# Expert feed-forward of one transformer block: group inputs from a 96-row fp32r stack, and one weight transposition bank per slot

## The diff under test

The group inputs become fp32r matmuls. For each group the 8 softmax columns and the 8 mask-up columns are laid in a stack of 12 blocks of 8 rows, 96 in all, of which three hold the high-low combinations (softmax high, low, high against mask-up high, high, low); the other nine blocks are zero on the softmax's side. `muT` and `softz` are now per group, made by 32 and 16 transpositions in `route`. The mask-up rows are loaded at the end of the load queue of the mixer's projections. The three down banks of a group are transposed in its own turn, the eight gate and up banks of the next group in the rest of that turn, each between half inner tiles or between pieces of the output, one at a time. The loops over the turns are written out.

```diff
@@ mixer_projections, sync
+            for c in range(MC):
+                sp.dma_start(keep.mu[:, c], io["L0_ffn_mask_up_w"][:, c * P:(c + 1) * P, :].rearrange("g p i -> p g i")).then_inc(keep.mu_in, 16)
@@ route
+        sst = p.sb("group_softmax_stack", [P, QT * FG, SR, GS], F32R)
+        mst = p.sb("mask_up_stack", [P, MC * FG + 3, 3, GS], F32R)
@@ route, scalar
-            act.wait_ge(s["muT_ps"], 1)
-            act.activation(keep.muT[0:E, :], ps_g[3][0:E, :], ACT.Copy).then_inc(keep.muT_ready, 1)
+            act.wait_ge(keep.mu_in, 16 * MC)
+            for part in range(2):
+                act.activation(mst[:, 0:MC * FG, part, :], mu[:].rearrange("p c g i -> p (c g) i"), ACT.Copy).then_inc(s["muh_ready"], 1)
+            for g in range(FG):
+                act.wait_ge(s["muT_ps"], g + 1)
+                act.activation(keep.muT[:, g, :], ps_g[2 + g % 2][0:SK, :], ACT.Copy).then_inc(keep.muT_ready, 1)
             steps(first, 2)
...
-            steps(first, NT)
+            act.wait_ge(s["softh_ready"], 1)
+            act.activation(sst[:, :, 2, :], two_part(sst[:, :, 0, :]), ACT.Copy).then_inc(s["softl_ready"], 1)
+            for n in (0, 2):
+                act.wait_ge(s["softT_ps"], n + 1)
+                act.activation(keep.softz[:, 2 * n:2 * n + 2, :], ps_s[n][0:SK, :].rearrange("p (g l) -> p g l", g=2), ACT.Copy).then_inc(keep.softz_ready, 1)
@@ route, vector
-            for g in range(FG):
-                dve.tensor_scalar(keep.softz[0:E, g * LQ:(g + 1) * LQ], softT[:], gmask[:, g:g + 1], None, ALU.mult).then_inc(keep.softz_ready, 1)
-            steps(first, NT)
+            dve.tensor_tensor(sst[:, :, 1, :], soft[:], two_part(sst[:, :, 0, :]), ALU.subtract).then_inc(s["softl_ready"], 1)
+            for n in (1, 3):
+                dve.wait_ge(s["softT_ps"], n + 1)
+                dve.tensor_copy(keep.softz[:, 2 * n:2 * n + 2, :], ps_s[n][0:SK, :].rearrange("p (g l) -> p g l", g=2)).then_inc(keep.softz_ready, 1)
@@ route, tensor
+            for g in range(FG):
+                if g >= 2:
+                    pe.wait_ge(keep.muT_ready, g - 1)
+                for c in range(MC):
+                    at = (c * FG + g) * 3 * GS
+                    last = pe.transpose(ps_g[2 + g % 2][0:SK, c * P:(c + 1) * P], two_part(mst_all[:, at:at + SK]), keep.ident[:])
+                last.then_inc(s["muT_ps"], 1)
...
+            for n in range(4):
+                for g in (2 * n, 2 * n + 1):
+                    for t in range(QT):
+                        col, at = (g - 2 * n) * LQ + t * P, (t * FG + g) * SK
+                        last = pe.transpose(ps_s[n][0:SK, col:col + P], two_part(sst_all[:, at:at + SK]), keep.ident[:])
+                last.then_inc(s["softT_ps"], 1)
@@ experts, vector
+            for g in range(FG):
+                more = g + 1 < FG
+                ahead = low_parts(dve, keep, g + 1, 1 - g % 2, 0, 2 * MC) if more else iter(())
+                steps(down, 1)
+                gated(g, 0)
+                steps(down, 2)
+                gated(g, 1)
+                steps(ahead, 2)
+                gated(g, 2)
+                steps(ahead, 1)
                 if more:
                     inputs(g + 1)
+                steps(ahead, 2)
+                add_output(g, 0)
+                steps(ahead, 2)
+                add_output(g, 1)
+                steps(ahead, 1)
+                down = low_parts(dve, keep, g + 1, 1 - g % 2, 2 * MC, NT)
@@ experts, tensor
                 for c in range(MC):
-                    last = pe.matmul(ps_x[:, c, :], keep.muT[:, c * P:(c + 1) * P], keep.softz[:, bass.ts(g, LQ)], start=True, stop=True)
+                    last = pe.matmul(ps_x[:, c, :], keep.muT[:, g, c * P:(c + 1) * P], keep.softz[:, g, :], start=True, stop=True)
...
+            for g in range(FG):
+                banks_at = iter([down, down, down, ahead, ahead, ahead])
                 pe.wait_ge(s["xl_ready"], g + 1)
                 for i in range(FT):
+                    gate_up(g, i, 0)
+                    steps(next(banks_at), 1)
+                    gate_up(g, i, 1).then_inc(s["gu_ps"], 1)
+                    steps(next(banks_at), 1)
                 if more:
                     inputs(g + 1)
+                steps(ahead, 1)
+                pe.wait_ge(s["wt_lo"], (g + 1) * NT)
                 for t in range(QT):
+                    output(g, t, range(FT - 1), False)
+                    steps(ahead, 1)
+                    output(g, t, (FT - 1,), True)
+                    steps(ahead, 1)
@@ declare_experts
+    keep.muT = f.sb("mask_up_rows_T", [SK, FG, DM], F32R)
+    keep.softz = f.sb("group_softmax_rows", [SK, FG, LQ], F32R)
```

More of the change, by code:

```diff
@@ L1592, in route @@
         gwT = p.sb("gate_T", [P, MC, E])
-        mu = p.sb("mask_up_rows", [P, MC, FG, GS])
+        mu = keep.mu
         idx = p.sb("expert_index", [E, E], I32)
@@ L1610, in route @@
         gsum = p.sb("group_sum", [P, QT * FG])
-        gmask = p.sb("group_rows", [E, FG])
-        softT = p.sb("group_softmax_T", [E, LQ])
+        sst = p.sb("group_softmax_stack", [P, QT * FG, SR, GS], F32R)
+        mst = p.sb("mask_up_stack", [P, MC * FG + 3, 3, GS], F32R)
         ps_h = [p.ps(f"ps_h{i}", [P, DM]) for i in range(2)]
         ps_g = [p.ps(f"ps_gt{i}", [P, DM]) for i in range(4)]
-        names = ("gw_in mu_in idx_in pool_c masks row_ready var_h rstd_h hn_ready hT_ps hT_ready gwT_ps gwT_ready lg_ps lgm_ready "
-                 "exp_ready we_ready weT_ps weT_ready pick_ready flat_ps fsub_ready fexp_ready soft_ready softT_ps softT_ready muT_ps "
-                 "softz_ready zero_ready")
+        ps_s = [ps_h[0], ps_h[1], ps_g[0], ps_g[1]]
+        mst_all = mst[:].rearrange("p n k i -> p (n k i)")
+        sst_all = sst[:].rearrange("p n k i -> p (n k i)")
+        names = ("gw_in idx_in pool_c row_ready var_h rstd_h hn_ready hT_ps hT_ready gwT_ps gwT_ready lg_ps lgm_ready "
+                 "exp_ready we_ready weT_ps weT_ready pick_ready flat_ps fsub_ready fexp_ready softh_ready softl_ready "
+                 "softT_ps muh_ready mul_ready muT_ps zero_ready")
         s = {n: p.sem("r_" + n) for n in names.split()}
@@ L1623, in _ @@
             sp.dma_start(gw[:], io["L0_ffn_gate_w"]).then_inc(s["gw_in"], 16)
-            for c in range(MC):
-                sp.dma_start(mu[:, c], io["L0_ffn_mask_up_w"][:, c * P:(c + 1) * P, :].rearrange("g p i -> p g i")).then_inc(s["mu_in"], 16)
             sp.dma_start(idx[:], io["L0_ffn_inv_map"].rearrange("a b -> (a b)").partition_broadcast(E)).then_inc(s["idx_in"], 16)
@@ L1630, in _ @@
             link = p.chain(pool, "r_pool_chain")
+            pool.memset(two_part(mst[:, MC * FG:, :, :]), 0.0).then_inc(s["zero_ready"], 1)
+            pool.memset(two_part(sst[:, :, 3:, :]), 0.0).then_inc(s["zero_ready"], 1)
             pool.memset(mhalf[:], -0.5).then_inc(s["pool_c"], 1)
@@ L1636, in _ @@
             pool.tensor_copy(rowf[:], row[:]).then_inc(s["row_ready"], 1)
[L1637 to L1646, removed]
         @block.scalar
         def _(act):
-            first = high_parts(act, keep, 0, 0)
+            first = high_parts(act, keep, 0, 0, 0, 2 * MC)
             act.wait_ge(s["gwT_ps"], 1)
             act.activation(gwT[:], ps_g[0][:, 0:MC * E].rearrange("p (c e) -> p c e", c=MC), ACT.Copy).then_inc(s["gwT_ready"], 1)
-            act.wait_ge(s["muT_ps"], 1)
-            act.activation(keep.muT[0:E, :], ps_g[3][0:E, :], ACT.Copy).then_inc(keep.muT_ready, 1)
+            act.wait_ge(keep.mu_in, 16 * MC)
[4 more added lines that the diff above has]
+                act.activation(keep.muT[:, g, :], ps_g[2 + g % 2][0:SK, :], ACT.Copy).then_inc(keep.muT_ready, 1)
             steps(first, 2)
@@ L1672, in _ @@
             link = p.chain(dve, "r_dve_chain")
-            first = low_parts(dve, keep, 0, 0)
+            first = low_parts(dve, keep, 0, 0, 0, 2 * MC)
             dve.wait_ge(keep.x2_ready, QT)
@@ L1678, in _ @@
             dve.tensor_scalar(hr[:], aggr[:, :, 1], 1e-5, None, ALU.add).then_inc(s["var_h"], 1)
+            dve.wait_ge(s["muh_ready"], 1)
+            dve.tensor_tensor(mst[:, 0:MC * FG, 2, :], mu[:].rearrange("p c g i -> p (c g) i"), two_part(mst[:, 0:MC * FG, 0, :]), ALU.subtract).then_inc(s["mul_ready"], 1)
             dve.wait_ge(s["rstd_h"], 1)
@@ L1717, in _ @@
             link(dve.reciprocal(gsum[:], gsum[:]))
[L1718 to L1723, removed]
-            for g in range(FG):
-                dve.tensor_scalar(keep.softz[0:E, g * LQ:(g + 1) * LQ], softT[:], gmask[:, g:g + 1], None, ALU.mult).then_inc(keep.softz_ready, 1)
-            steps(first, NT)
-            dve.wait_ge(s["zero_ready"], 1)
+            dve.tensor_tensor(sst[:, :, 0, :], soft[:], bc(gsum[:], 2, GS), ALU.mult).then_inc(s["softh_ready"], 1)
+            link(dve.tensor_tensor(soft[:], soft[:], bc(gsum[:], 2, GS), ALU.mult))
+            dve.wait_ge(s["softh_ready"], 1)
```

(176 more changed lines are left out.)

## The program it belongs to

```python
scores = softmax(x @ gate_w.T)                     # x: layer-normed, 256 x 512
topk_w, topk_idx = top_k(scores, 8)
w_e = zeros((N, 64)).at[arange(N)[:, None], topk_idx].add(topk_w)
flat = w_e[:, inv_map]                             # N x 8 groups x 8
scalar = flat.sum(-1)
soft = softmax(where(flat == 0, NEG_INF, flat), axis=-1)
xg = x[:, None, :] + einsum('ngi,ghi->ngh', soft, mask_up_w)
g = einsum('ngh,gih->ngi', xg, gate_proj_w)
u = einsum('ngh,gih->ngi', xg, up_proj_w)
a = silu(g) * u
d = einsum('ngi,ghi->ngh', a, down_proj_w)
y = einsum('ng,ngh->nh', scalar, d)
```

## Where the time went without the edit

| quantity | value |
|---|---|
| time, median of 3 | 906.72 us (904.33 to 908.07) |
| span of the profiled execution | 901.2 us |
| TensorE matmul busy | 746.3 us (83%) |
| VectorE busy | 569.3 us (63%) |
| ScalarE busy | 368.5 us (41%) |
| `route`, first to last work | 711.1 to 739.1 us |
| `group_softmax_rows`, eight VectorE copies in `route` | 2.19 us from 732.76 |
| one turn of `experts` | 806.04 to 825.39 us |
| last turn and the output | 883.18 us to the end |

### Profiler output for the unedited kernel

The page is one execution under the profiler, slowest core; times in us unless marked ns, Lnnn a source line. Parts: engine busy times, 40 slices in busy tenths (PEclk is TensorE's granted clock), DMA queues, the critical chain, the costliest instruction groups (busy, mean ns, idle before and its releaser), DMA issues. The chain is left out here.

```text
span 901.2 us, 15416 instructions
## 1 busy us (share of the span) xinstructions
PE 746.3 (83%) x5193; PEld 540.5 (60%) x5193; DVE 569.3 (63%) x1242; ACT 368.5 (41%) x694; POOL 187.3 (21%) x169
## 2 busy tenths in 40 slices
PE   3758749998999889799979999557969658999997
PEld 2347625775557755457745554256835447888886
DVE  3863975689856887366896661327673356766664
ACT  2241614455654555344555555014533123334330
POOL 2011513312343123232224445003000200000000
PEclk9877957998999988699989999768989769999999
DMA  9620144211552114532017520122560112443300
GB/s 310 225 82 31 36 99 100 58 30 36 147 155 56 31 36 112 147 76 56 21 36 223 149 53 1 31 44 71 175 192 1 14 38 85 132 132 97 96 1 24
DMA packets 47308, 77.48 MB, mean 86 GB/s; under 512 B 15024, under 2 KB 27328, under 8 KB 47008
## 3 DMA queue, kind: packets, MB, share of 16 engines
q1 hardware_dynamic: 45328, 73.78, 29.4%
q10 hardware_dynamic: 1904, 2.74, 0.9%
HBM read 39.80 MB, written 5.24 MB: 50 GB/s over the span
## 5 line engine op out<-in xcount | busy, mean ns | idle before, releaser
L846 DVE TENSOR_REDUCE row_max<-ps_m 128x1 f32<-128x512 f32 (+1 forms) x256 | 167.6, 682 | 86.2 <-PE ps_m L944 86.2
L686 POOL TENSOR_TENSOR probs_pair_sum<-probs 128x512 f32<-128x512 f32 x112 | 142.6, 1280 | 304.1 <-PE ps_o L988 185.5
L746 ACT ACTIVATE probs<-ps_e 128x512 f32<-128x512 f32 x240 | 140.6, 598 | 123.3 <-PE ps_e L961 112.2
L944 PE MATMUL ps_m<-k_stack,q_group 96*128 96x512 f32 (+1 forms) x256 | 116.6, 478 | 14.6 <-DVE row_max L846 8.2
L961 PEld LDWEIGHTS ps_e<-q_group,k_stack 98*128 98x128 f32 (+1 forms) x512 | 92.9, 202 | 56.0 <-issue 40.3
L961 PE MATMUL ps_e<-q_group,k_stack 98*128 98x256 f32 (+1 forms) x512 | 114.1, 313 | 6.7 <-issue 4.4
L975 PE MATMUL ps_o<-probs,v 128*32 128x256 f32 (+1 forms) x1024 | 96.2, 415 | 0.2 <-ACT probs L750 0.2
L923 PE MATMUL ps_kv<-w_group,ctx_T_hi 128*128 128x256 f32 x448 | 83.8, 289 | 10.7 <-ACT v_new L703 8.3
L944 PEld LDWEIGHTS ps_m<-k_stack,q_group 96*128 96x128 f32 x256 | 50.3, 205 | 54.7 <-DVE row_max L846 34.1
L923 PEld LDWEIGHTS ps_kv<-w_group,ctx_T_hi 128*128 128x128 f32 x448 | 67.3, 193 | 16.7 <-ACT v_new L703 12.8
L703 ACT ACTIVATE v_new<-ps_kv 128x256 f32<-128x256 f32 x48 | 18.4, 384 | 70.1 <-DVE k_centred L788 70.1
(11 more groups left out here) (344 smaller groups left out, 1371.3 us busy)
## 6 DMA issues: line engine op xcount, KB each, us to landing
k_stack<-k_T_hi SPq DMA_DIRECT2D x128, 128.0 KB, 2.4
k_stack<-k_T_lo SPq DMA_DIRECT2D x64, 128.0 KB, 2.4
v<-v_new SPq DMA_DIRECT2D x12, 512.0 KB, 3.9
down_rows<-L_ffn_down_proj_w SPq DMA_DIRECT2D x8, 704.0 KB, 7.1
w_in_rows<-L_attn_W_in SPq DMA_DIRECT2D x18, 256.0 KB, 2.7
ctx_in<-ctx SPq DMA_DIRECT2D x8, 512.0 KB, 13.0
gate_rows<-L_ffn_gate_proj_w SPq DMA_DIRECT2D x8, 512.0 KB, 4.0
up_rows<-L_ffn_up_proj_w SPq DMA_DIRECT2D x8, 512.0 KB, 5.3
```

Of the source, the lines that this page charges most:

```text
L686: pool.tensor_tensor(prs[:, pair % 2, :], pr[:, (u - 1) % PR].rearrange("p t l -> p (t l)"), pr[:, u % PR].rearrange("p t l -> p (t l)"), ...
L746: act.activation(pr[:, u % PR].rearrange("p t l -> p (t l)"), ps_e[u % 2][:], ACT.Exp).then_inc(s["p_ready"], 1)
L846: dve.reduce_max(mx[:, t, kb:kb + 1], ps_m[u % 2][:, 0:keys_in(kb)], AX.X).then_inc(s["mx_ready"], 1)
L944: pe.matmul(ps_m[u % 2][:, 0:m], qg[0:3 * HD, h, t * P:(t + 1) * P], kst[h % 2][0:3 * HD, kb * BK:kb * BK + m], start=True, stop=True).the ...
```

## On the chip

The edit cost 1.6% of the run time.

The changed kernel took 921.35 us, the median of 4 runs (916.24 to 924.86). Beside runs of the kernel before (907.39 us, 904.33 to 909.14) the ratio is 1.0165, with a 95% interval of 1.012 to 1.0209. That is outside the predicted range, and on the other side.

What follows compares the result with a forecast made beforehand. The prediction took TensorE's own stream at full clock, with one hole a turn, to set the time in the expert turns. Its terms, -3 - 2.7 + 2.1 + 1.3, given as about -2.4 us, led to 904 us, range 897 to 909.

Steps and rivals of the forecast that it cites:

- The new wait: Expert turns: TensorE's sixth bank waits for the fourth's low part behind VectorE's input chain, giving back about 2.2 us a turn.
- a turn gets some 0.4 us shorter: Expert turns: 2.6 us saved less about 2.2 us given back, 3 us in all seven.
- misread hole: Near each turn's end: TensorE's wait for a down bank's high copy and low part, 1.35 us, would go.
- The input matmuls: Expert turns: in fp32r they take 0.5 us instead of 1.75 us, 1.25 us less per turn.
- 2.1 us more in the stage: Routing stage: router starts about 3.7 us later, only some 1.6 us is given back; 2.1 in the sum.
- 2.7 us less in the first input matmuls: First turn, at the lower clock: input matmuls shrink from 3.77 us to about 1 us.
- two and three more down banks: Three down banks added to the last turn and two no longer hidden in the first cost about 1.3 us.
- -3 - 2.7 + 2.1 + 1.3: Whole kernel, in us: seven turns, first input matmuls, routing stage, down banks; the prediction gave about -2.4 us.

## Looking back

### Why the prediction was wrong

It forecast 904 us, hardly a change; 921 us came. The main cause is VectorE's order in the expert turns. It makes TensorE stand 2.1 us a turn for one low part, and after most of these stops TensorE's granted clock falls, which cost 7.4 us over the turns. The turns and the output took 164.5 us instead of 155.0. A second cause, 4.4 us, lies in the mixer. With one low part moved ahead of the input chain the kernel took 901.53 us, less than before the change (ratio 0.9939), and the turns and the output 148.6 us. With the wait left and only filled by useless matmuls they took 157.6 us against 164.7 of the changed kernel on the same chip.

**The new wait was foreseen, with its size.** The prediction said that the sixth of the banks prepared for the next group would wait some 2.2 us a turn for the fourth bank's low part, queued behind VectorE's steps for the next group's input. The trace has seven such waits of up to 2.1 us, 14.9 us in all.

**What it missed is the clock.** The step that failed was that such a wait costs only its own length: "That gives back about 2.2 us: a turn gets some 0.4 us shorter". After the wait TensorE's granted clock averaged 0.68 over 4.6 us in one turn, a mix of its levels of 1.2 and 2.4 GHz, and six output matmuls took 2.46 instead of 1.43 us. Five of the six middle turns took 20.7 to 21.0 us this way; the one whose clock stayed up took 19.43. With the wait filled all of them took 19.4 us. The waits of 1.0 us before the change, and those of 0.8 us with the better order, left the clock at full speed. The Trainium skill, "TensorE: Matmul & The Clock Gate", section "A second HAM failure mode: psum-queue depth-cycling", tells of a kernel in which TensorE idles briefly and often between groups of matmuls and its clock goes up and down, so that the rate falls though each matmul at full clock is as long as ever. The trace agrees: the six output matmuls take 1.43 us in the turn at full clock and in the filled kernel, and 2.46 to 2.62 us where the clock fell.

**The turn at full clock was undersized as well.** Some 18.95 us was forecast for it, 0.4 us less than before the change (19.35); 19.43 came, 0.1 us more. Most of the difference is a misread hole. The prediction took the 1.35 us in which the chain of the kernel before runs through a down bank's high copy and low part as idle time of TensorE. During the high copy TensorE transposes another down bank, and it stands only 0.98 us, 6.8 us in seven times; so 0.37 us less could be saved. The rest is TensorE's own work: it was busy 17.31 us in the turn instead of 18.37, which is 1.06 us less where 1.25 was forecast. The wait itself was 2.12 us, a little under the 2.2 forecast.

**The input matmuls gained what was said.** In the first turn they shrank from 3.77 to 0.72 us, and in the others from 1.75 to about 0.56 us (to the next piece), 1.2 us a turn; 1.25 was forecast. TensorE's busy time in a turn fell a little less, by 1.06 us, since work in pieces takes longer: the output matmuls take 1.43 and 0.73 us twice, 4.32 us, against 4.22 in one piece, and the gate and up matmuls 8.56 us against 8.43.

**The routing stage came out near the sum.** Forecast: 2.1 us more in the stage, 2.7 us less in the first input matmuls, 0.6 us less together. Measured: 1.3 us less. The eight copies of the transposed mask-up rows do come ahead of everything, and the router's matmuls start 4.2 us later after the mixer's end, where 3.7 was forecast; from there to the first input matmul the stage gives back 2.4 us, where 1.6 was forecast. This holds with the mask-up rows loaded early; with the loads in the stage itself it took 38.9 us, 3.0 us more.

**The mixer was left out of the sum.** The prediction had no term for the early load of the mask-up rows. It costs 4 us there: the queue needs 8.12 us to issue three of these loads, the next stage's queue starts only when they are through, and TensorE, after 3.65 us of standing, has a granted clock of 0.60 for the next 7 us (1.00 before). With the loads back in the routing stage the mixer took 58.6 us instead of 63.0, but the routing stage 3.0 us more, so that the early load as a whole is worth only 1.4 us of the loss.

The account for the turns and the output, 9.5 us, goes by turns. The slower clock: five middle turns at a sum of 104.5 us against 5 x 19.43, +7.4. The six middle turns at full clock: 6 x 19.43 against 116.5 before, +0.1; in them the longer waits (2.1 instead of 1.0 us) and the shorter input matmuls cancel. The first turn: 21.44 against 20.47, +1.0. The last turn and the output: 19.13 against 18.02, +1.1. The last two took in two and three more down banks, for which 1.3 us had been forecast and 2.1 came. The prediction's own sum, -3 - 2.7 + 2.1 + 1.3, is -2.3 and not -2.4, which changes nothing. The fp32r stack on its own is not to blame: with old placement and old loads the kernel took 906.34 us, the same as before the change (ratio 1.0002).

### What to carry to other kernels

Before splitting a helper engine's work into slots between the main engine's pieces, write down both engines' queues in order and look for the long chain (here 3.1 us of input steps) that stands ahead of a short item the main engine needs soon; one item moved across it was worth 16 to 20 us here. A stop of TensorE is to be priced at its length plus the slow stretch that may follow: here 2.1 us, and in five of seven turns another 1.3 to 1.6 us. A hole is to be read from the idle time of the engine itself and not from the chain, which follows other engines while this one may still work (here 1.35 us in the chain, 0.98 us of standing). And a load moved to an earlier stage can hold that stage's end by its issue alone, so its issue times belong to the sum.

### What the runs showed of the hardware

- An idle stretch of 2.1 us was in most turns followed by a fall of the granted clock, and in a few was not, in the same execution: the same six output matmuls took 2.45 to 2.62 us or 1.42 to 1.43 us. In the three profiles with this stretch (the changed kernel twice, and once with its mask-up loads moved back) the fall came after 5 of 7 stretches each time. Stretches of 0.8 and 1.0 us, seven each in four other kernels, were never followed by one, nor were the seven that useless matmuls filled up to 0.25 us. The filling made the turns and the output 7.1 us shorter.
- Issuing one of the mask-up loads (32 KB in rows of 32 bytes) held the queue for up to 4.5 us (median 1.77) right behind a load of 2 MB, and for 0.58 us (median) as the kernel before issued them in the routing stage; from issue to landing they took 6.5 and 2.7 us (medians). The Trainium skill, "DMA: Bandwidth & Descriptors", section "Issuing engines are not separate DMA queues", calls the time to start a DMA usually small beside the DMA itself. Here, right behind the large load, it was not: 4.5 us at most beside 8.4 us at most to landing.
- The same code, up to the last projection, ended at 647.5, 650.4 and 656.9 us in three executions of two kernels, two of them of the same kernel. A single pair of profiles cannot place a difference of 6 us there.
